# A windowed-attention, causal-attention and expert kernel on eight cores: idle TensorE products in other places, gate products on 128 rows, a bias product ahead of its wait, new orders

## The diff under test

It pads the biases and the transposed gates with zero rows to 128 partitions, so that E2s's products have 128 rows in place of 8. The transposed gates move from `nr` to a free part of a `qkf` buffer that GpSimd clears in the new phase E0. In WOp the bias products become two of 512 columns a pair's phase in place of four of 256, and they stand ahead of the wait for the turned operand. The idle products move: 12 before G4q of pair 1 go, and seven places have 56 in all, where two had 20. Waits in several phases move behind the place for the idle products. The orders of all engines change.

```diff
-FILL = {("M0", 0): 8, ("G4q", 1): 12}
+FILL = {("LM1b", 1): 4, ("LM2b", 0): 16, ("M0", 0): 16, ("M2", 0): 8, ("S23", 0): 4, ("Ws0", 1): 6, ("Ws1", 0): 2}
...
-        eb = sb("eb", [EXPERTS, D])
+        eb = sb("eb", [P, D])
...
-        gT = lg
+        gT = [b[:, NT * D:NT * D + TOK] for b in (qkf0, qkf1)]
...
+            sp.wait_ge(pads_ready, 4)
             for dst, src in ((identb[:], c_identb), ...
-                             (eb[:], expert_b), ...
+                             (eb[0:EXPERTS], expert_b), ...
...
+                if phase == "E0":
+                    b, c = BUF["E1a", i, 0]
+                    wait(pool, full[b], c + 1)
+                    pool.memset(gT[i], 0.0).then_inc(S["gt_zero"], 1)
...
-                    act.activation(gT, p6[0:EXPERTS, :], ACT.Copy).then_inc(S["p6_free"], 1)
+                    wait(act, S["gt_zero"], at("gt_zero", "E0", i, 1))
+                    act.activation(gT[i][0:EXPERTS, :], p6[0:EXPERTS, :], ACT.Copy).then_inc(S["p6_free"], 1)
...
             def keep_warm(phase, i, b):
-                pe.wait_ge(later_loaded, 16 * LATER)
-                for _ in range(FILL[phase, i]):
+                n = FILL.get((phase, i), 0)
+                if n:
+                    pe.wait_ge(later_loaded, 16 * LATER)
+                for _ in range(n):
                     pe.matmul(pb[b][:, 0:512], identb[:], causal_q[:].unsqueeze(1).to_broadcast([P, 4, P]), start=True, stop=True)
...
             def project(phase, i, turned, col):
+                b, c = BUF[phase, i, 0]
+                wait(pe, free[b], c)
+                keep_warm(phase, i, b)
+                if phase == "WOp":
+                    pe.wait_ge(pads_ready, 4)
+                    pe.wait_ge(bias_ready, 2)
+                    for half in range(2):
+                        pe.matmul(pb[b][:, 512 * half:512 * half + 512], halves[:], bias[:].unsqueeze(1).to_broadcast([P, 2, D]),
+                                  start=True, stop=False, skip_group_check=True)
                 b0, c0 = BUF[turned, i, 0]
                 wait(pe, free[b0], c0 + 1)
-                b, c = BUF[phase, i, 0]
-                wait(pe, free[b], c)
-                if phase == "WOp":
-                    pe.wait_ge(pads_ready, 3)
-                    pe.wait_ge(bias_ready, 2)
                 for t in range(NT):
-                    if phase == "WOp":
-                        pe.matmul(pb[b][:, D * t:D * t + D], halves[:], bias[:], start=True, stop=False)
...
                     for t in range(NT):
-                        o = pe.matmul(pb[b][:, D * t:D * t + D], gT[:, P * t:P * t + P], eb[:], start=True, stop=True)
+                        o = pe.matmul(pb[b][:, D * t:D * t + D], gT[i][:, P * t:P * t + P], eb[:], start=True, stop=True)
```

TensorE's order, as the largest example of the new lists (before, then after):

```diff
-        G4k.0 M0.0 M1.0 M2.0 M3.0 Mr.0 G4q.1 G4k.1 Ws0.0 M0.1 Ws1.0 M1.1 Wv0.0 M2.1 M3.1 Wv1.0 Ws2.0 Ws3.0 Mr.1 Wt0.0
-        Wv2.0 Wt1.0 Wt2.0 Wv3.0 Wt3.0 WOt.0 Ws0.1 WOp.0 Ws1.1 Wv0.1 Ws2.1 Wt0.1 L1t.0 Ws3.1 Wv1.1 Wv2.1 L2.0 Wt1.1 Wt2.1
-        LM1a.0 LM1b.0 Wv3.1 Wt3.1 LM1c.0 WOt.1 LM2a.0 LM2b.0 LM1r.0 LM2c.0 WOp.1 S10.0 S11.0 V10.0 S12.0 L1t.1 V11.0
...
+        M1.0 M2.0 M3.0 Mr.0 G3d.1 Ws0.0 G4q.1 G4k.1 Ws1.0 Wv0.0 M0.1 M1.1 M2.1 M3.1 Ws2.0 Wt0.0 Wv1.0 Ws3.0 Mr.1 Wv2.0
+        Wv3.0 Wt1.0 Wt2.0 Wt3.0 WOt.0 Ws0.1 WOp.0 Ws1.1 Wv0.1 Ws2.1 L1t.0 Wv1.1 Ws3.1 Wt0.1 L2.0 Wt1.1 LM1a.0 LM1b.0
+        Wv2.1 LM1c.0 Wv3.1 Wt2.1 Wt3.1 LM2a.0 WOt.1 LM2b.0 LM1r.0 LM2c.0 WOp.1 S10.0 S11.0 V10.0 S12.0 V11.0 S13.0 L1t.1
```

More of the change, by code:

```diff
@@ L85 @@
 "tensor": """
-        G1.0 G2a.0 G2b.0 G1.1 T1.0 G3a.0 G2a.1 G2b.1 G3b.0 G3c.0 T2.0 T4.0 G3a.1 G3d.0 T3.0 G3b.1 G3c.1 G4q.0 G3d.1
-        G4k.0 M0.0 M1.0 M2.0 M3.0 Mr.0 G4q.1 G4k.1 Ws0.0 M0.1 Ws1.0 M1.1 Wv0.0 M2.1 M3.1 Wv1.0 Ws2.0 Ws3.0 Mr.1 Wt0.0
-        Wv2.0 Wt1.0 Wt2.0 Wv3.0 Wt3.0 WOt.0 Ws0.1 WOp.0 Ws1.1 Wv0.1 Ws2.1 Wt0.1 L1t.0 Ws3.1 Wv1.1 Wv2.1 L2.0 Wt1.1 Wt2.1
-        LM1a.0 LM1b.0 Wv3.1 Wt3.1 LM1c.0 WOt.1 LM2a.0 LM2b.0 LM1r.0 LM2c.0 WOp.1 S10.0 S11.0 V10.0 S12.0 L1t.1 V11.0
-        S13.0 LM2r.0 L2.1 S20.0 V12.0 V13.0 S21.0 LT1.0 LM1a.1 V20.0 V21.0 S22.0 LM1b.1 V22.0 S23.0 LM1c.1 V23.0 LM2a.1
@@ L91 @@
-        LT2.0 LOt.0 LM1r.1 LM2b.1 LOp.0 S10.1 S11.1 V10.1 LM2c.1 V11.1 S12.1 S13.1 LM2r.1 V12.1 V13.1 E1a.0 S20.1 LT1.1
-        S21.1 E1b.0 S22.1 E1c.0 V20.1 V21.1 S23.1 V22.1 E2s.0 V23.1 LT2.1 X0.0 LOt.1 X1.0 LOp.1 X2.0 X3.0 X4.0 E1a.1
-        X5.0 E1b.1 X6.0 E1c.1 X7.0 X0.1 X1.1 E2s.1 X2.1 X3.1 X4.1 X5.1 X6.1 X7.1
+        G1.0 G2a.0 G2b.0 G1.1 G3a.0 G2a.1 G2b.1 G3b.0 G3c.0 T1.0 T4.0 T2.0 G3d.0 G3a.1 T3.0 G3b.1 G4q.0 G3c.1 G4k.0 M0.0
+        M1.0 M2.0 M3.0 Mr.0 G3d.1 Ws0.0 G4q.1 G4k.1 Ws1.0 Wv0.0 M0.1 M1.1 M2.1 M3.1 Ws2.0 Wt0.0 Wv1.0 Ws3.0 Mr.1 Wv2.0
@@ new lines @@
+        Wv3.0 Wt1.0 Wt2.0 Wt3.0 WOt.0 Ws0.1 WOp.0 Ws1.1 Wv0.1 Ws2.1 L1t.0 Wv1.1 Ws3.1 Wt0.1 L2.0 Wt1.1 LM1a.0 LM1b.0
+        Wv2.1 LM1c.0 Wv3.1 Wt2.1 Wt3.1 LM2a.0 WOt.1 LM2b.0 LM1r.0 LM2c.0 WOp.1 S10.0 S11.0 V10.0 S12.0 V11.0 S13.0 L1t.1
+        LM2r.0 V12.0 V13.0 S20.0 LT1.0 S21.0 V20.0 S22.0 V21.0 L2.1 S23.0 LM1a.1 V22.0 LM1b.1 LM1c.1 LM2a.1 LM2b.1 V23.0
+        LM1r.1 LT2.0 LM2c.1 LOt.0 S10.1 LOp.0 LM2r.1 S11.1 V10.1 S12.1 V11.1 S13.1 E1a.0 V12.1 V13.1 S20.1 LT1.1 S21.1
+        E1b.0 S22.1 V20.1 V21.1 E1c.0 S23.1 V22.1 X0.0 V23.1 E2s.0 LT2.1 X1.0 LOt.1 X2.0 LOp.1 X3.0 X4.0 E1a.1 X5.0
@@ L94 @@
+        E1b.1 X6.0 E1c.1 X7.0 E2s.1 X0.1 X1.1 X2.1 X3.1 X4.1 X5.1 X6.1 X7.1
     """,
     "scalar": """
[L96 to L99, removed]
@@ L100 @@
-        E1a.0 S20.1 S21.1 E1b.0 E1c.0 S22.1 Q2a.1 E2s.0 S23.1 Q2b.1 LOt.1 E1n.1 E1a.1 E1b.1 E1c.1 E2s.1
+        G1.0 P1.0 G2b.0 G1.1 G3a.0 G2b.1 G3b.0 G3c.0 P2.0 T2.0 G3a.1 G3d.0 G3n.0 G3b.1 G4q.0 G4k.0 G4o.0 G3c.1 P3.0 Mr.0
+        G3d.1 G3n.1 Ws0.0 G4q.1 G4k.1 Ws1.0 Wv0.0 Ws2.0 Wv1.0 Ws3.0 Mr.1 Wv2.0 G4o.1 Wv3.0 WOt.0 Ws0.1 Ws1.1 L1n.0 Wv0.1
+        Ws2.1 L1t.0 Ws3.1 Wv1.1 L2.0 Wv2.1 Wv3.1 WOt.1 LM1r.0 S10.0 S11.0 L1n.1 S12.0 Q1a.0 S13.0 L1t.1 LM2r.0 Q1b.0
+        S20.0 S21.0 S22.0 Q2a.0 L2.1 S23.0 Q2b.0 LM1r.1 LOt.0 S10.1 LM2r.1 S11.1 E1n.0 S12.1 S13.1 Q1a.1 E1a.0 Q1b.1
@@ L101 @@
+        S20.1 S21.1 E1b.0 S22.1 E1c.0 S23.1 Q2a.1 E2s.0 Q2b.1 LOt.1 E1n.1 E1a.1 E1b.1 E1c.1 E2s.1
     """,
     "vector": """
[L103 to L106, removed]
@@ L107 @@
-        LM1a.1 LM1b.1 LM1c.1 LT2y.0 LM2a.1 LOt.0 LM2b.1 LOp.0 LM2c.1 E1n.0 E1a.0 LT1y.1 E1c.0 E2y.0 LT2y.1 X0.0 LOt.1
-        X1.0 LOp.1 E1n.1 X2.0 X3.0 X4.0 E1a.1 X5.0 E1c.1 X6.0 X7.0 X0.1 X1.1 E2y.1 X2.1 X3.1 X4.1 X5.1 X6.1 X7.1
+        G1.0 G2a.0 G2b.0 P1.0 G3x.0 G1.1 G2a.1 G2b.1 G3x.1 T0.0 T1.0 G3a.0 T4.0 G3b.0 G3c.0 T2.0 G3d.0 T3.0 G3s.0 G3n.0
+        T5.0 G3a.1 G4b.0 G4q.0 G3b.1 P2.0 M0.0 G4l.0 G3c.1 M1.0 M2.0 M3.0 P3.0 G3d.1 G3s.1 G3n.1 Ws0.0 G4b.1 G4q.1 G4l.1
+        M0.1 M1.1 M2.1 M3.1 Ws1.0 Wt0.0 Ws2.0 Ws3.0 Wt1.0 Wt2.0 Wt3.0 WOt.0 WOp.0 Ws0.1 L1n.0 Ws1.1 L1t.0 Ws2.1 Wt0.1
@@ L109 @@
+        Wt1.1 L2.0 Ws3.1 LM1a.0 LM1b.0 LM1c.0 Wt2.1 Wt3.1 LM2a.0 WOt.1 LM2b.0 LM2c.0 WOp.1 L1n.1 L1t.1 LT1y.0 L2.1
+        LM1a.1 LM1b.1 LM1c.1 LM2a.1 LM2b.1 LT2y.0 LM2c.1 LOt.0 LOp.0 E1n.0 E1a.0 LT1y.1 E1c.0 E2y.0 LT2y.1 X0.0 X1.0
+        LOt.1 X2.0 LOp.1 E1n.1 X3.0 X4.0 E1a.1 X5.0 E1c.1 X6.0 X7.0 E2y.1 X0.1 X1.1 X2.1 X3.1 X4.1 X5.1 X6.1 X7.1
     """,
     "gpsimd": """
-        P3.0
+        P3.0 E0.0 E0.1
     """,
@@ L174 @@
     "e_var": dict(E1n=1), "e_seed": dict(E1n=1), "e_norm": dict(E1n=4), "e_xh": dict(E1a=1),
-    "g_exp": dict(E1c=1), "g_ready": dict(E1c=1),
+    "g_exp": dict(E1c=1), "g_ready": dict(E1c=1), "gt_zero": dict(E0=1),
     "v_step": dict(G1=4, G2a=2, G2b=4, G3n=5, LT1y=2, LT2y=2, E1n=12, E1c=9, L1n=12,
@@ L187 @@
 OWNER = {name: "vector" for name in PER} | {name: "scalar" for name in SCALAR_SEMS}
-OWNER |= {name: "tensor" for name in PER if name[0] == "p"} | {"l_av": "tensor", "x_half": "tensor"}
+OWNER |= {name: "tensor" for name in PER if name[0] == "p"} | {"l_av": "tensor", "x_half": "tensor", "gt_zero": "gpsimd"}
 def head(ct, odd, j):
@@ L366, in _ @@
                 sp.dma_start(raw[k][:, a:b], w_all[k, :, a:b]).then_inc(w_loaded[n], 16)
+            sp.wait_ge(pads_ready, 4)
             for dst, src in ((identb[:], c_identb), (causal_q[:], c_causal_q), (causal_k[:], c_causal_k), (tri[:], c_tri),
-                             (eb[:], expert_b), (gb[:], gate_b), (graw[:], gate_w.rearrange("c p e -> p c e"))):
+                             (eb[0:EXPERTS], expert_b), (gb[:], gate_b), (graw[:], gate_w.rearrange("c p e -> p c e"))):
                 sp.dma_start(dst, src).then_inc(later_loaded, 16)
@@ L629, in _ @@
             v.memset(p7[:], 0.0)
+            v.memset(eb[:], 0.0).then_inc(pads_ready, 1)
             v.memset(bias[0:BIAS].bitcast(F32), 0.0).then_inc(pads_ready, 1)
@@ L987, in high_low @@
                 for n, (k, a, b) in enumerate(terms):
-                    o = pe.matmul(dst, lhs[a](k), rhs[b](k), start=first and n == 0, stop=n == len(terms) - 1)
```

(30 more changed lines are left out.)

## The computation

```python
# x: (32, 16, 16, 256) f32
x = x + windowed_attention(group_norm(x))       # 8x8 windows shifted by 4, 16 heads of 16, q and k normalized
                                                # per head, relative-position bias table, mask, output product + bo
t = x as tokens
t = t + causal_attention(layer_norm(t))         # 16 heads of 16, w_qkv, w_out
g = softmax(layer_norm(t) @ gate_w.T + gate_b)  # 8 experts, the two largest gates are kept
t = t + sum over the two of g[e] * (layer_norm(t) @ expert_w[e].T + expert_b[e])
```

## Where the time went without the edit

| | before |
|---|---|
| time, median of 3 runs (lowest, highest) | 321.68 us (320.55, 322.92) |
| the profiled execution's own time | 320.36 us |
| span of the profiled core, the slowest of 8 | 318.5 us |
| spans of the eight cores | 312.8 to 318.5 us |
| granted clock of the eight cores | 0.871 to 0.895; of the profiled core 0.871 |
| busy: PE, PEld, DVE, ACT, POOL | 265.0, 194.1, 183.1, 119.4, 3.6 us |
| chain that ended last | PE 58%, DVE 22%, ACT 11%, issue 4%, DMA 3% |

### Its profile

How to read it: one execution, slowest core, us unless ns; L and a number is a source line. 1 busy time by engine, 2 the same in 40 slices (tenths; PEclk the granted TensorE clock), 3 DMA queues, 4 the chain that set the end, 5 groups by cost and what they waited for, 6 DMA issues and landing times.

```text
span 318.5 us, 7519 instructions; the slowest of 8 cores (312.8 to 318.5 us)
## 1 busy us (share of the span) xinstructions
PE 265.0 (83%) x3296; PEld 194.1 (61%) x3296; DVE 183.1 (57%) x410; ACT 119.4 (37%) x231; POOL 3.6 (1%) x12
## 2 busy tenths in 40 slices
PE   2578597878989679797769999979899899898995
PEld 1366485435656477574537577547476688576784
DVE  3567836997712325714676631568453357948565
ACT  3626627616324544464020647421675310110000
POOL 4000000000000000000000000000000000000000
PEclk9999969569755969998576999999999789999599
DMA  7970040000000000000000000000000000000000
GB/s 147 352 239 2 1 145 22 2 0 2 4 2 2 2 2 3 2 4 0 2 1 0 2 2 2 2 2 0 3 2 2 2 0 19 16 16 16 19 17 33
DMA packets 5600, 8.71 MB, mean 27 GB/s; under 512 B 1684, under 2 KB 4480, under 8 KB 5312
## 3 DMA queue, kind: packets, MB, share of 16 engines
q1 hardware_dynamic: 5120, 8.08, 8.6%
q10 hardware_dynamic: 288, 0.13, 0.2%
q0 software_dynamic: 160, 0.02, 0.0%
HBM read 6.92 MB, written 1.05 MB: 25 GB/s over the span
## 4 chain that ended last, share of the span: by engine, by line
PE 58%; DVE 22%; ACT 11%; issue 4%; DMA 3%; SPq 0%; DVEq 0%; ACTq 0%
PE p L988 25%; PE p L1273 3%; DMA ring<-in_x_win 3%; PE p L1016 3%; ACT ring L596 3%; DVE res L705 3%; PE p L1182 3%; PE p L1332 2%; PE p L1350 2%; PE p L1257 2%; DVE lm L918 2%; PE p L1289 2%; PE p L1192 2%; PE p L1321 2%; ACT split_buf L578 2%
## 5 line engine op out<-in xcount | busy, mean ns | idle before, releaser
L705 DVE SCALAR_TENSOR_TENSOR res<-p,gates,res 128x256 f32<-128x256 f32 x64 | 30.8, 483 | 12.2 <-PE p L988 9.8
L918 DVE TENSOR_REDUCE lm<-p 128x4 f32<-128x1024 f32 (+1 forms) x24 | 28.2, 1219 | 13.9 <-PE p L1192 13.9
L988 PE MATMUL p<-w_h,s_h 128*128 128x256 f32 (+1 forms) x80 | 28.0, 349 | 5.0 <-ACT lv L480 2.9
L578 ACT ACTIVATE split_buf<-p 128x768 f32<-128x768 f32 x32 | 24.1, 806 | 20.6 <-PE p L1332 20.5
L988 PE MATMUL p<-w_h 128*128 128x512 f32 x64 | 27.6, 432 | 1.2 <-DVE res L705 1.2
L596 ACT ACTIVATE ring<-p 64x512 f32<-64x512 f32 x32 | 18.9, 592 | 21.8 <-PE p L1273 21.5
L988 PE MATMUL p<-w_l,s_h 128*128 128x256 f32 (+1 forms) x80 | 27.1, 339 | 0.0
L988 PE MATMUL p<-w_h,s_l 128*128 128x256 f32 (+1 forms) x80 | 26.9, 337 | 0.0
L988 PE MATMUL p<-w_l,w_h 128*128 128x512 f32 x64 | 26.8, 419 | 0.0
L988 PE MATMUL p<-w_h,w_l 128*128 128x512 f32 x64 | 26.6, 416 | 0.0
L988 PEld LDWEIGHTS p<-w_h,s_h 128*128 128x128 f32 x80 | 17.7, 222 | 6.9 <-issue 5.2
(11 more groups left out here) (231 smaller groups left out, 514.8 us busy)
## 6 DMA issues: line engine op xcount, KB each, us to landing
heads<-in_w_all SPq DMA_DIRECT2D x4, 512.0 KB, 8.3
heads<-in_w_all SPq DMA_DIRECT2D x2, 1024.0 KB, 13.6
res<-in_x_nat SPq DMA_DIRECT2D x2, 512.0 KB, 4.5
out<-res SPq DMA_DIRECT2D x8, 128.0 KB, 1.7
oT<-in_x_win SPq DMA_DIRECT2D x1, 512.0 KB, 3.5
ring<-in_x_win SPq DMA_DIRECT2D x1, 512.0 KB, 10.3
ebias<-ebias SPq DMA_DIRECT2D x1, 256.0 KB, 3.1
pick<-in_c_pick SPq DMA_DIRECT2D x1, 128.0 KB, 7.1
```

Of the source, the lines that this page charges most:

```text
L578: act.activation(ring_l[:, 2 * (m % 2) + s], pb[b][:].rearrange("p (h c) -> p h c", h=2)[:, :, 0:384], ACT.Exp).then_inc(free[b], 1)
L705: v.scalar_tensor_tensor(res[i][:, t, :], pb[b][:, D * k:D * k + D], gates[i][:, 4, t, e:e + 1], res[i][:, t, :], ALU.mult, ALU.add).then_ ...
L918: v.tensor_reduce(dst, src, AX.X, ALU.max).then_inc(free[b], 1)
L988: o = pe.matmul(dst, lhs[a](k), rhs[b](k), start=first and n == 0, stop=n == len(terms) - 1)
```

## On the chip

Faster: a run takes 1.2% less time than it did.

| | before | after |
|---|---|---|
| median (lowest, highest), 6 runs each | 321.12 us (317.81, 322.92) | 316.56 us (314.93, 318.31) |
| ratio to before, 95% interval | | 0.9875 (0.9837 to 0.9912) |
| span of the profiled execution, slowest core | 318.5 us | 314.6 us |
| mean span of the eight cores | 316.4 us | 311.0 us |
| mean time of a core at the low clock | 77.7 us | 56.5 us |

The account below looks back on a forecast made before the run. TensorE was taken to bound the kernel, busy 265 of 318.5 us with its clock at 0.871. Gains and costs of 10.4 + 1 - 3 + 1 = 9.4 us gave 312 us, 8 times in 10 between 303 and 320.

Parts of the forecast that it names:

- The padding takes away the low stretches in the experts: Experts: gate products, 4.3 us in all, stand right ahead of both low stretches; 128 rows replace 8; no separate size.
- About half of the low time goes, 40 us of 82: TensorE, whole kernel: about 40 us at 1.2 GHz goes, clock rises from 0.871 to about 0.94; 10.4 us gained.
- Low time becomes time at 0.45 x 0.58 = 0.26 us a us: TensorE: 45% of product time at half clock is recoverable, times its 58% share of the chain of waits.
- A quarter of the added idle products lies on the path, 3 us: 36 more idle products, some 11 us; most run in waits, a quarter falls on the path, 3 us lost.
- The orders gain 1 us: New orders of the engines: counted as about 1 us gained.
- The bias products ahead of their wait save 1 us: WOp: bias products fill part of the 2.0 us of idle time there, saving about 1 us.
- The rival in the prediction: TensorE: clock doesn't rise, 36 idle products take 17 us, half delays ready work; 330 us; slower by over 1%: 0.09.

## Afterwards

### Why the prediction was too large

**Main cause of the outcome.** The gate products with the experts' biases, on 128 rows in place of 8, keep TensorE's clock at 2.4 GHz in the experts, and that is where the measured gain comes from. The kernel before with the padding alone took 317.36 us (ratio 0.9877), the whole change 316.56 us (0.9875), and the changed kernel with 8 rows again 320.09 us (0.9965, interval 0.9929 to 1.0001). The products themselves last 391 ns on 8 rows and 392 on 128; with 8, the experts' products behind them ran at 1.2 GHz for 3.4 or 6.8 us, behind the first pair's on all eight cores of the kernel before and behind the second pair's on four. With the padding alone 3.2 of the 4.1 us by which the mean span of the cores fell lie in the last two stages, where the experts are; the rest goes with low time that varies from execution to execution. The idle products and the orders together brought nothing that these runs can tell from zero.

**What was forecast:** 321.7 - 9.4 = 312 us. Measured: 4.0 us gained by the ratio. Step by step:

- *The padding takes away the low stretches in the experts.* Right. Their low time ahead of the last product went from 7.2 us a core to none, and so it did with the padding alone.
- *About half of the low time goes, 40 us of 82.* This step failed. 21 us of 77.7 went. Up to the second WOp 49.5 us of 69.5 remain, and 6.0 us are new, between the second WOp and the first LOp, on six of eight cores. I had placed the recovery wherever an idle product was added and hadn't asked what TensorE does behind it. Behind the places around M (the row maxima of the windowed attention), products on 16 and 32 rows and waits follow, and a low stretch of 20.5 to 27.3 us from about 85 us on stands in every core's record after the change. In the new one, TensorE waits on row maxima of VectorE, 1.24 us each, with only short products between. That these products and waits bring the clock down is argued from where they stand and was not tried by itself.
- *Low time becomes time at 0.45 x 0.58 = 0.26 us a us.* Roughly borne out: 21.2 us less low time would give 5.5 us, and the mean span of the cores fell by 5.4 us. That close a match is luck in part, since the next two points are in it too. Within the kernel after, the two cores without the new stretch need 51.6 us from the second WOp to the first LOp; those with 6.8 us of it 53.9 to 54.0, those with 10.2 us 55.5 to 55.6. So this stretch costs 0.34 to 0.39 us a us.
- *A quarter of the added idle products lies on the path, 3 us.* Too small. On the eight cores 4.6 to 7.9 us of idle products lie on the chain that ended last, where before there were none between 50 and 240 us. In the whole change with eight more of them ahead of LM1b of pair 1, a phase of the causal attention's row maxima, that piece of the chain grew from 0.97 to 2.69 us and the kernel took 318.94 us (ratio 0.9912 in place of 0.9875).
- *The orders gain 1 us.* Wrong taken alone. With the padding and the old idle places the new orders gave 322.72 us (ratio 1.0029), where the padding with the old orders gave 317.36 (0.9877): 1.5% slower, with 13.2 us of new low time between the second WOp and the first LOp. The first of these two kernels also has the early bias products and moved waits. The new idle places on the new orders then give 1.5% back. With the padding and the old orders the new idle places took 323.57 us (1.0058).
- *The bias products ahead of their wait save 1 us.* Not settled. The kernel with the padding, early bias products, moved waits and old orders and idle places had a ratio of 0.984 (0.977 to 0.991) from two executions, or 0.992 from four, that with the padding alone 0.9877 (0.9836 to 0.9917). Their group fell from 3.2 to 1.5 us, and the 2.0 us of waiting in front of it to 0.3.

So the sum failed in two terms. The low time recovered was counted at twice its size, 40 us for 21, so that this term was 10.4 us where the same rate gives 5.5. The price of the idle products was counted as 3 us, where 4.6 to 7.9 us of them lie on the chain. The idle places and orders cost about what they bring, and what remains is the padding's 4 us.

The rival in the prediction, that the clock doesn't rise and idle products delay ready work (330 us), is the mechanism of one experiment in part: with the old orders and the new idle places, 16 idle products took 5.12 us of the chain, the first 3 us of them at the low clock, right when the operand of the windowed attention's output product was ready. The whole change did raise the clock.

The Trainium skill, "TensorE: Matmul & The Clock Gate", in its part "What's actually happening", says "the default state is throttled, and activity releases the throttle", and ties that to how busy the PE has been. By these traces busy time alone doesn't tell: in the kernel before, the granted clock was 0.50 from 252 to 256 us with TensorE busy all the 4 us, and 16 products of equal length on more rows removed it. The same page, in its section "Why this matters for your kernels", says that a single product on 32 rows takes the time of one on 128; the 391 and 392 ns here agree, for 8 rows.

What stays open: whether the 8 rows matter as rows of the array that work or by another property of the two forms. Other row counts were not tried, nor was padding any other narrow product, such as those of 16 and 32 rows around the low stretch at 85 us. Nor is it known why old orders with old idle places work about as well as new with new.

### What to carry to other kernels

Where the granted clock is low behind a group of products on few rows, pad that group with zero rows first: it cost no TensorE time here (391 to 392 ns) and gave 1.2% alone. Idle products cost most here where their buffer came free only together with the operand of real work, 5.12 us in one kernel: read on the chain of waits whether idle products stand there, not in the sum of idle time. Judge orders and idle places as a pair: either of them, put with the padding without the other, was slower than the kernel before with the padding alone, the new orders by 1.5%, the new idle places by 1.8%. Early bias products and moved waits, which both had, may be a part of that.

### What the runs showed of the hardware

- TensorE's granted clock fell behind gate products on 8 rows while TensorE was busy (0.80 in 4 us without a pause, in the changed kernel with 8 rows again), and it didn't behind the same products on 128 rows. In the kernel before it was 7.2 us a core at 1.2 GHz in the last two stages, ahead of the last product, and none with this edit alone.
- Cores with the same program differ in their low stretches. In one execution of the kernel after, core 3 had 42 us at the low clock and a span of 305.2 us, and core 7 63 us and 314.6 us. The metric is the slowest core, so it takes the unlucky pattern. Core 3 is 7.1 us ahead of core 7 at the second WOp, so its work from 201 to 209 us is about that of core 7 from 208 to 216 us, where core 7 fell to 0.50. TensorE of core 3 was no busier there (2.81 us against 2.78 in the first 4 us) and kept the full clock:

```profile
201.00:205.00 4.00, 2.81 (x32) 1.00 0.00 0
205.00:209.00 4.00, 2.41 (x52) 1.00 0.00 0
```
